# One causal mask product per bank over both of its diagonal blocks, in the attention of a four-block hybrid kernel

## The chip, the cores and the metric

The kernel runs on one core of one Trainium2 chip. The metric is the device time of one launch in microseconds, lower is better. Three runs of the kernel before are given, and one more execution was taken with the hardware profiler.

## The reference, cut to what matters

The reference is a chain of four residual blocks on an input of 4 sequences x 512 tokens x 256 features: a gated linear recurrence, a mixture of experts (16 experts, the best 2 of each token, and a shared one), a causal attention with 16 heads of 16 features, and the same mixture of experts again. The change is in the attention:

```python
x = x + attn_a(layernorm(x))
x = x + moe(layernorm(x))
x = x + attn_b(layernorm(x))      # the block that is changed
x = x + moe(layernorm(x))

def attn_b(x, wq, wk, wv, tau, nu):          # H = 16 heads, D = 16
    q, k, v = (l2norm(split_heads(x @ w.T)) for w in (wq, wk, wv))
    scores = einsum('bhqd,bhkd->bhqk', q, k) * tau
    scores = where(tril(ones(T, T)), scores, -inf)
    p = softmax(scores, axis=-1)
    return merge_heads(einsum('bhqk,bhkd->bhqd', p, v)) * nu
```

## The kernel before

The program is a sequence of stages, each with one instruction stream for each engine, and a barrier of all engines between them: the recurrence, `moe("m1", 0)`, `attention()`, `moe("m2", 1)`.

`attention()` works through 8 half-sequences `u` (a sequence, and 8 of its 16 heads). It is a software pipeline written out by hand: a loop over 143 slots `g`, and in each slot every engine does whatever is due, in the order in which the code lists it. A half occupies its offsets from 14u: the products for q, k and v in slots 0 to 3 (L1166 to L1168, `G_QKV`), norms on DVE and POOL (a Newton chain of small POOL operations, L1435 to L1440, started by DVE's first guess in slots 2 and 4), the turning of q and k through staging tiles `stq` and `stk` in slots 8, 9, 11 and 12 (L1261, `G_STT`), a first pass of scores in slots 14 to 24 (`G_X`), a second one in slots 29 to 40 (`G_S`), and the products with v from slot 32 on (L1310, `G_PV`). So three halves are in flight at a time. On TensorE the order within a slot is first pass, second pass, q/k/v, turning, outputs, other work, products with v.

The first pass (L1203) computes the scores with queries on the partitions, only to find the row maxima: `XB` is two banks, one for each head of a pair, and DVE's `tensor_reduce` (L1521) takes the negated maximum of each. TensorE waits for that before it writes the bank again (`c_max`). A bank holds `nh` heads of width `w = (qt+1)*128`: four of 128 for qt=0, two of 256 for qt=1 (slots 15 and 16 of a half), one of 384 for qt=2, one of 512 for qt=3. The second pass (L1230) computes the scores with keys on the partitions, for the three banks `SB`, and ScalarE's exponential (L1338) empties them to `pball`. Its `STEPS` take key block 0 (512 queries wide), key block 1 (384), and key blocks 2 and 3 together in one bank (256 and 128 wide; offsets 5, 6, 11 and 12 behind slot 28 of a half).

The two heads of a pair use rows 0 to 63 and 64 to 127 of TensorE's array (`rows_of`) and different banks. Scores that are to be masked get a product of an identity (`identb`, bf16) with a mask tile (`maskb` or `maskTb`, 128x128, zero or -1e30) added onto the 128 columns of the diagonal block, which uses the whole array. The line numbers L1209 and L1233 are those of the mask products; L1198 is the one mask product that covers a whole bank of four blocks, for qt=0, with the mask operand broadcast.

Two engines' orders matter near the end. In slot 134 TensorE does the three small rank products for the next stage (L654 to L656); DVE turns them into slots, and POOL then sends rows in slots 135 to 140, two indirect DMAs in each (L679), ahead of its last addition to `x_all` (L1457, slot 142). The barrier follows.

Of the kernel before, what the change touches and what calls it, by code (L numbers as in the profile page):

```python
# [16 lines left out]
P = 128  # L17
# [50 lines left out]
def hybrid_kernel(nc, x, mats_a, w_qkv, gate_w, w1, w2, vecs, b_out, tau, nu, sel, out):  # L68
    ctx = ExitStack()
    with ctx:  # L70
# [18 lines left out]
        identb = sb("identb", [P, P], BF16)  # L89
        maskb = sb("maskb", [P, P], BF16)  # L90
        maskTb = sb("maskTb", [P, P], BF16)
# [943 lines left out]
        def attention():  # L1035
            c_ctx = ExitStack()
            with c_ctx:
# [3 lines left out]
                SB, XB, PV, TB = banks[0:3], banks[3:5], banks[5], banks[6:8]  # L1041
# [13 lines left out]
                qT = [sbc(f"qT{i}", [P, HP, T], F32R) for i in range(3)]  # L1055
                kT = [sbc(f"kT{i}", [P, HP, T], F32R) for i in range(3)]
# [85 lines left out]
                with nc.Block() as block:  # L1142
# [12 lines left out]
                    def _(pe):  # L1155
# [21 lines left out]
                        def rows_of(h):  # L1177
                            return slice((h % 2) * 64, (h % 2) * 64 + 64)
# [4 lines left out]
                        for g in range(N_SLOT):  # L1183
                            for i, off in enumerate(G_X):
                                u = half(g, off)
                                if u is None:
                                    continue
                                if i == 0:
                                    pe.wait_ge(c_qT, TT * (u + 1))
                                    pe.wait_ge(c_kT, TT * (u + 1))  # L1190
                                two = (2 * i, 2 * i + 1)
                                if u or i:
                                    pe.wait_ge(c_max, NU * u + 2 * i)
                                qt, _, nh = UNITS[2 * i]
                                w = (qt + 1) * P
                                if qt == 0:
                                    for k in two:
                                        pe.matmul(XB[k % 2][:, :], identb[:, :], maskb[:, :].unsqueeze(1).broadcast_to([P, nh, P]),  # L1198
                                                  start=True, stop=False)
                                for j in range(nh):  # L1200
                                    for k in two:
                                        h = UNITS[k][1] + 2 * j
                                        last = pe.matmul(XB[k % 2][:, j * w:(j + 1) * w], qT[u % 3][rows_of(h), h // 2, qt * P:(qt + 1) * P],  # L1203
                                                         kT[u % 3][rows_of(h), h // 2, 0:w], start=(qt > 0), stop=(qt == 0 and j == nh - 1))
                                        if qt == 0 and j == nh - 1:
                                            last.then_inc(c_sc, 1)
                                    if qt > 0:
                                        for k in two:
                                            last = pe.matmul(XB[k % 2][:, (j + 1) * w - P:(j + 1) * w], identb[:, :], maskb[:, :],  # L1209
                                                             start=False, stop=True)  # L1210
                                            if j == nh - 1:
                                                last.then_inc(c_sc, 1)

                            for i, off in enumerate(G_S):
                                u = half(g, off)
                                if u is None:
                                    continue
                                if i == 0:
                                    pe.wait_ge(c_nmd, 32 * (u + 1))
                                v, pair_ = divmod(i, 2)  # L1220
                                grp, js = STEPS[v]
                                seq = [NS * HG * u + HG * v + 2 * pair_ + k for k in range(2)]
                                if seq[1] >= 3:
                                    pe.wait_ge(c_p, seq[1] - 2)
                                c = 0
                                for j in js:
                                    w = T - j * P
                                    for k in range(2):
                                        h = grp * HG + 2 * pair_ + k
                                        pe.matmul(SB[seq[k] % 3][:, c:c + w], kT[u % 3][rows_of(h), h // 2, j * P:(j + 1) * P],  # L1230
                                                  qT[u % 3][rows_of(h), h // 2, j * P:], start=True, stop=False)
                                    for k in range(2):
                                        last = pe.matmul(SB[seq[k] % 3][:, c:c + P], identb[:, :], maskTb[:, :], start=False, stop=True)  # L1233
                                        if j == js[-1]:
                                            last.then_inc(c_pT, 1)
                                    c += w

                            for t, off in enumerate(G_QKV):
                                u = half(g, off)
# [420 lines left out]
```

## Time and profile before

| | |
|---|---|
| median of three runs | 903.54 us (903.42 to 905.33) |
| the profiled execution | 909.62 us |
| its span, first to last instruction | 907.9 us |
| PE busy | 670.1 us (74%), 4036 matmuls |
| PE weight loads busy | 500.7 us (55%) |
| DVE busy | 513.7 us (57%) |
| ACT busy | 345.1 us (38%) |
| POOL busy | 304.7 us (34%) |
| mean granted TensorE clock | 0.823 of full speed |

A share of the span is an average over stages. The attention runs from about 378 to 735 us of the span. Matmuls are pipelined, so what one costs is read from start to start and not from its duration. In the timeline, neighbours of one kind are merged: "x2" is a pair of instructions, with the start of the first and the time to the end of the last.

### The profile page before, as it was taken

The page shows a single profiled execution, that of the slowest core. Times are in us where ns is not written, and L with a number is a line of the kernel's source. Part 1 is how long each engine was busy: PE and PEld are TensorE (multiplying, and loading weights), DVE is VectorE, ACT ScalarE, POOL GpSimd, SP SyncE. Part 2 cuts the span into 40 slices and gives each one's busy share as a digit, 9 for nine tenths or more (in the row PEclk, how much of TensorE's full clock was granted, in tenths as well). Part 3 has the DMA queues.
Part 4 walks back from the last instruction along what each step waited for, and adds up shares of the span by engine and source line. Part 5 has one row for each costly group of instructions (what it writes and reads, how often), then busy time and mean ns, then how long its engine had stood idle before and what let it go on. Part 6 is the DMA issues. An engine that isn't in the chain of part 4 may idle for free. (4 is left out here: it accounts for less than half of the span.)

```text
span 907.9 us, 13302 instructions
## 1 busy us (share of the span) xinstructions
PE 670.1 (74%) x4036; PEld 500.7 (55%) x4036; DVE 513.7 (57%) x1316; ACT 345.1 (38%) x687; POOL 304.7 (34%) x571
## 2 busy tenths in 40 slices
PE   0834936376999903588898999889899755799970
PEld 0734736376999903455455455546434355699960
DVE  3766664873544428475765747574655427644426
ACT  1660755111344302224546545555525320144420
POOL 2302103374255524341441514142410365045550
PEclk9976867577999966567999779979967777899995
DMA  6001005353444235244433324333100154344328
GB/s 246 1 0 47 1 0 123 89 188 106 134 142 129 71 137 176 93 141 141 159 123 131 105 95 141 108 127 107 36 1 1 36 134 148 99 142 141 105 76 283
DMA packets 76335, 96.78 MB, mean 107 GB/s; under 512 B 6668, under 2 KB 66284, under 8 KB 76012
## 3 DMA queue, kind: packets, MB, share of 16 engines
q1 hardware_dynamic: 33228, 38.97, 15.0%
q10 hardware_dynamic: 35360, 35.93, 11.8%
q0 software_dynamic: 7680, 21.05, 6.6%
q8 instruction: 35, 0.57, 0.3%
q14 instruction: 32, 0.26, 0.1%
HBM read 34.61 MB, written 61.18 MB: 106 GB/s over the span
## 5 line engine op out<-in xcount | busy, mean ns | idle before, releaser
L1521 DVE TENSOR_REDUCE nmx<-bank 128x1 f32<-128x512 f32 (+3 forms) x176 | 104.5, 635 | 64.3 <-PE bank L1209 51.9
L789 POOL DMA_INDIRECT ydst<-yo_m,idb_m x96 | 92.1, 959 | 129.1 <-ACT yo_m L840 84.8
L1338 ACT ACTIVATE pball<-bank 128x384 f32<-128x384 f32 (+1 forms) x192 | 90.5, 523 | 101.2 <-PE bank L1233 101.2
L1029 PE MATMUL bank<-w2m_m,uT_m 88*128 (+1 forms) x512 | 123.5, 385 | 0.0
L1029 PEld LDWEIGHTS bank<-w2m_m,uT_m 88*128 88x128 f32 x512 | 94.5, 195 | 10.9
L919 DVE SCALAR_TENSOR_TENSOR uu_m<-th_m,bank 128x352 f32<-128x352 f32 x64 | 33.3, 521 | 108.7 <-ACT th_m L834 108.6
L679 POOL DMA_INDIRECT xreg<-xnm,slot x64 | 63.6, 993 | 59.5 <-DVE slot L672 41.2
L834 ACT ACTIVATE th_m<-bank 128x352 f32<-128x352 f32 x64 | 29.6, 463 | 105.7 <-PE bank L999 105.7
L1203 PE MATMUL bank<-kT,qT 64*128 64x128 f32 (+3 forms) x256 | 55.8, 465 | 15.2 <-DVE nmx L1521 15.0
L999 PE MATMUL bank<-w1m,xgt_m 128*128 x384 | 65.2, 313 | 0.0
L1230 PE MATMUL bank<-qT,kT 64*128 64x128 f32 (+3 forms) x256 | 59.8, 463 | 4.1 <-ACT pball L1338 3.3
L840 ACT ACTIVATE yo_m<-bank 128x512 f32<-128x512 f32 x48 | 28.7, 597 | 80.3 <-PE bank L1029 80.3
L999 PEld LDWEIGHTS bank<-w1m,xgt_m 128*128 128x128 f32 x384 | 57.6, 190 | 0.1
L1203 PEld LDWEIGHTS bank<-kT,qT 64*128 64x128 f32 x256 | 26.0, 218 | 50.9 <-DVE nmx L1521 27.8
L1310 PE MATMUL bank<-pball,vx 128*32 128x128 f32 (+3 forms) x512 | 53.7, 524 | 0.2 <-ACT pball L1338 0.2
L1435 POOL TENSOR_TENSOR nrt<-nry 128x48 f32<-128x48 f32 x48 | 13.5, 282 | 105.6 <-DVE nry L1539 103.0
L1010 PE MATMUL bank<-ident,uu_m 128*88 128x128 f32 x256 | 40.4, 282 | 6.3 <-DVE uT_m L927 4.1
L927 DVE COPY uT_m<-bank 88x512 f32<-88x512 f32 x64 | 43.5, 680 | 2.0 <-PE bank L1010 2.0
L1230 PEld LDWEIGHTS bank<-qT,kT 64*128 64x128 f32 x256 | 26.7, 205 | 29.8 <-ACT pball L1338 15.6
L1569 DVE CAST kT<-bank 128x512 fp32r<-128x512 f32 x32 | 22.1, 689 | 35.6 <-PE bank L1261 35.4
L827 ACT ACTIVATE xgt_m<-bank 128x512 f32<-128x512 f32 x48 | 28.5, 593 | 34.3 <-PE bank L980 34.3
L1261 PE MATMUL bank<-ident,stq 128*128 128x128 f32 x128 | 24.3, 321 | 22.5 <-POOL stk L1449 22.4
(244 smaller groups left out, 1397.7 us busy)
## 6 DMA issues: line engine op xcount, KB each, us to landing
xreg<-zrow ACTq DMA_DIRECT2D x34, 1032.0 KB, 5.1
xg_m<-xreg SPq DMA_DIRECT2D x96, 129.0 KB, 2.1
w2m_m<-w SPq DMA_DIRECT2D x2, 2816.0 KB
pball<-ydst SPq DMA_DIRECT2D x16, 256.0 KB, 4.3
gy_m<-ydst SPq DMA_DIRECT2D x16, 256.0 KB, 4.3
w1m<-w SPq DMA_DIRECT2D x2, 1496.0 KB, 10.5
xreg<-zrow SPq DMA_DIRECT2D x16, 129.0 KB, 2.4
x_all<-x SPq DMA_DIRECT2D x4, 512.0 KB, 6.1
```

Of the source, the lines that this page charges most:

```text
L679: pool.indirect_dma_start(out=xreg[turn], out_offset=bass.IndirectOffsetOnAxis(ap=slot[k][:, t:t + 1], axis=0), in_=xm[:, t, :], in_offset ...
L789: pool.indirect_dma_start(out=ydst, out_offset=bass.IndirectOffsetOnAxis(ap=idb[p % NID][:, i:i + 1].bitcast(U32), axis=0), in_=yo[p % NY] ...
L919: dve.scalar_tensor_tensor(out=uu[i % 2][:, :], in0=th[i % 2][:, :], scalar=1.0, in1=eZ[i % 2][:, 0:2 * H], op0=ALU.add, op1=ALU.mult).the ...
L927: dve.tensor_copy(uT[i % 2][:, :, :, :].rearrange("p i m t -> p (i m t)"), eU[0:HB, :]).then_inc(m_uh, 1)
L999: ins = pe.matmul(eZ[i % 2][:, k * H:(k + 1) * H], rows, w1m[:, kk, cols], start=(kk == 0), stop=(kk == KD - 1))
L1010: ins = pe.transpose(eU[0:HB, (k * 2 + m) * P:(k * 2 + m + 1) * P], uu[i % 2][:, k * H + m * HB:k * H + (m + 1) * HB], ident[:, :])
L1029: ins = pe.matmul(eY[i % 2][:, k * D:(k + 1) * D], uT[i % 2][:, k, m, :], w2f[:, cols], start=(m == 0), stop=(m == 1))
L1203: last = pe.matmul(XB[k % 2][:, j * w:(j + 1) * w], qT[u % 3][rows_of(h), h // 2, qt * P:(qt + 1) * P], kT[u % 3][rows_of(h), h // 2, 0:w] ...
L1230: pe.matmul(SB[seq[k] % 3][:, c:c + w], kT[u % 3][rows_of(h), h // 2, j * P:(j + 1) * P], qT[u % 3][rows_of(h), h // 2, j * P:], start=Tru ...
L1310: last = pe.matmul(PV[i * VC:(i + 1) * VC, j * P:], vx[u % 3][:, j, grp * HG + i, :], pb[v % 2 * HG + i][:, c:c + w], start=(j == 0), stop ...
L1338: act.activation(pb[v % 2 * HG + 2 * pair_ + k][:, 0:w], SB[n % 3][:, 0:w], ACT.Exp).then_inc(c_p, 1)
L1521: dve.tensor_reduce(nmx[u % 2][:, h % 2, h // 2:h // 2 + nh, qt], XB[k % 2][:, 0:nh * (qt + 1) * P].rearrange("p (h w) -> p h w", h=nh), A ...
```

## The change

Where a bank holds two diagonal blocks (qt=1 in the first pass, key blocks 2 and 3 in the second), the kernel before masks each block by a product of its own, right behind that block's scores. Now the scores of both blocks are computed first, and then one product per bank adds the mask to both blocks, by an output of two separate runs of 128 columns and a mask operand that is broadcast. Only the first score product of a bank has `start=True`; the second is written with `start=False`, since a start in the same bank would make the mask replace the first block's scores instead of being added. Banks with one block (qt=2 and 3, key blocks 0 and 1) keep one mask product. The increments of `c_sc` and `c_pT` stay with each bank's last mask product, and the waits stay where they were.

```diff
-                                                         kT[u % 3][rows_of(h), h // 2, 0:w], start=(qt > 0), stop=(qt == 0 and j == nh - 1))
+                                                         kT[u % 3][rows_of(h), h // 2, 0:w], start=(qt > 0 and j == 0),
+                                                         stop=(qt == 0 and j == nh - 1))
                                         if qt == 0 and j == nh - 1:
                                             last.then_inc(c_sc, 1)
-                                    if qt > 0:
-                                        for k in two:
-                                            last = pe.matmul(XB[k % 2][:, (j + 1) * w - P:(j + 1) * w], identb[:, :], maskb[:, :],
-                                                             start=False, stop=True)
-                                            if j == nh - 1:
-                                                last.then_inc(c_sc, 1)
+                                if qt > 0:
+                                    for k in two:
+                                        ends = XB[k % 2][:, 0:nh * w].rearrange("p (n w) -> p n w", n=nh)[:, :, w - P:]
+                                        pe.matmul(ends, identb[:, :], maskb[:, :].unsqueeze(1).broadcast_to([P, nh, P]),
+                                                  start=False, stop=True).then_inc(c_sc, 1)
...
-                                                  qT[u % 3][rows_of(h), h // 2, j * P:], start=True, stop=False)
-                                    for k in range(2):
-                                        last = pe.matmul(SB[seq[k] % 3][:, c:c + P], identb[:, :], maskTb[:, :], start=False, stop=True)
-                                        if j == js[-1]:
-                                            last.then_inc(c_pT, 1)
+                                                  qT[u % 3][rows_of(h), h // 2, j * P:], start=(j == js[0]), stop=False)
                                     c += w
+                                nd = len(js)
+                                for k in range(2):
+                                    diag = SB[seq[k] % 3][:, :].rearrange("p (n q) -> p n q", n=2)[:, 0:nd, 0:P]
+                                    pe.matmul(diag, identb[:, :], maskTb[:, :].unsqueeze(1).broadcast_to([P, nd, P]),
+                                              start=False, stop=True).then_inc(c_pT, 1)
```

## Rows read from the trace of the kernel before

**Rows 1.** The page: busy time, share of the span and instructions of each engine.

```profile
PE 670.1 (74%) x4036; PEld 500.7 (55%) x4036; DVE 513.7 (57%) x1316; ACT 345.1 (38%) x687; POOL 304.7 (34%) x571
```

**Rows 2.** Windows: stretch and length; busy of PE, PEld, DVE, ACT, POOL; PEclk, DMA.

```profile
430.00:480.00 50.00, 44.70 (x335) 25.38 (x336) 36.47 (x86) 27.59 (x63) 21.07 (x64) 0.97 0.38 128
640.00:700.00 60.00, 55.56 (x363) 27.79 (x362) 32.11 (x72) 28.43 (x62) 9.52 (x22) 0.74 0.01 2
```

**Rows 3.** Waits of PE from 430 to 700 us: total us, times, longest.

```profile
PE bank L1203 <- DVE nmx L1521: 9.9, 13, 1.7
PE bank L1271 <- ACT qT L1360: 4.5, 6, 0.9
PE bank L1261 <- POOL stk L1449: 3.6, 10, 0.5
PE bank L1230 <- DMA qT<-nmT: 0.7, 1, 0.7
```

**Rows 4.** PE groups by form, 378 to 736 us: count, busy us, mean ns, idle before.

```profile
L1233 PE MATMUL bank<-maskTb,identb 128*128 128x128 bf16 x256 | 39.6, 241 | 0.0
L1209 PE MATMUL bank<-maskb,identb 128*128 128x128 bf16 x192 | 30.4, 246 | 0.0
L1203 PE MATMUL bank<-kT,qT 64*128 64x256 f32 x64 | 14.5, 450 | 2.9 <-DVE nmx L1521 2.9
L1230 PE MATMUL bank<-qT,kT 64*128 64x128 f32 x64 | 11.4, 352 | 0.0
```

**Rows 5.** PE timeline, first pass, qt=1, full clock: start, us, instructions, count.

```profile
548.29 0.39 PE L1203 MATMUL bank<-kT,qT 64*128 64x256 f32 x2
548.61 0.29 PE L1209 MATMUL bank<-maskb,identb 128*128 128x128 bf16 x2
548.83 0.38 PE L1203 MATMUL bank<-kT,qT 64*128 64x256 f32 x2
```

**Rows 6.** PE timeline, the same at half clock, in another half-sequence.

```profile
419.31 0.58 PE L1203 MATMUL bank<-kT,qT 64*128 64x256 f32 x2
419.82 0.40 PE L1209 MATMUL bank<-maskb,identb 128*128 128x128 bf16 x2
420.15 0.58 PE L1203 MATMUL bank<-kT,qT 64*128 64x256 f32 x2
```

**Rows 7.** PE timeline, first pass, qt=0: at half clock, then at full clock.

```profile
380.57 1.01 PE L1198 MATMUL bank<-maskb,identb 128*128 128x512 bf16 x2 [0.88 <-DVE kT L1569]
381.51 1.11 PE L1203 MATMUL bank<-kT,qT 64*128 64x128 f32 x8
382.56 0.69 PE L1166 MATMUL bank<-wqkv,xTh_c 128*128 128x384 f32 x1
...
453.51 0.61 PE L1198 MATMUL bank<-maskb,identb 128*128 128x512 bf16 x2
454.05 0.66 PE L1203 MATMUL bank<-kT,qT 64*128 64x128 f32 x8
454.64 0.45 PE L1166 MATMUL bank<-wqkv,xTh_c 128*128 128x384 f32 x1
```

**Rows 8.** PE timeline, slots 11 and 12: second pass, key blocks 2 and 3, turning.

```profile
447.21 0.39 PE L1230 MATMUL bank<-qT,kT 64*128 64x256 f32 x2
...
447.74 0.33 PE L1230 MATMUL bank<-qT,kT 64*128 64x128 f32 x2
448.00 0.28 PE L1233 MATMUL bank<-maskTb,identb 128*128 128x128 bf16 x2
448.50 0.66 PE L1261 MATMUL bank<-ident,stq 128*128 128x128 f32 x4 [0.21 <-POOL stk L1449]
...
451.09 0.66 PE L1261 MATMUL bank<-ident,stq 128*128 128x128 f32 x4 [0.50 <-POOL stk L1449]
```

**Rows 9.** PE timeline, first pass, slots 5 and 6 of one half.

```profile
592.58 0.44 PE L1203 MATMUL bank<-kT,qT 64*128 64x384 f32 x2
...
595.92 0.69 PE L1203 MATMUL bank<-kT,qT 64*128 64x384 f32 x2 [1.67 <-DVE nmx L1521]
```

**Rows 10.** PE timeline: the rank product of slot 134.

```profile
713.18 0.22 PE L656 MATMUL bank<-incl,onesb 128*128 128x16 bf16 x1
```

**Rows 11.** POOL timeline: first and last of twelve sends, and the last addition.

```profile
716.98 1.12 POOL L679 DMA_INDIRECT xreg<-xnm,slot  x1 [14.31 <-DVE slot L672]
...
731.69 0.96 POOL L679 DMA_INDIRECT xreg<-xnm,slot  x1 [0.30 <-issue]
732.67 0.73 POOL L1457 TENSOR_TENSOR x_all<-x_all,osum 128x256 f32<-128x256 f32 x1
```

## The prediction

> **What bounds the kernel now.** I read the page's engine line first, then the windows of the attention, then who TensorE waits for, then its groups by form, and at last the timeline around the instructions that the diff touches. Over the whole span TensorE is busy 74% [rows 1], which says little; in the attention it is 44.70 of 50 us in one stretch and 55.56 of 60 in another, while DVE, the next, has 36.47 and 32.11 [rows 2]. From 430 to 700 us TensorE waits for named work only some 23 us of 270: 9.9 us for DVE's maxima, 4.5 for ScalarE's copies of qT, 3.6 for POOL's staging tiles, 0.7 for a DMA, and smaller ones [rows 3]. So in most slots the attention goes at TensorE's pace, and what is taken from its stream comes back, unless the next slot starts with a wait for somebody else. The second thing to see is the clock: the granted mean is 0.97 in one stretch and 0.74 in the other [rows 2], a mixture of 1.2 and 2.4 GHz, so every price has two values.
>
> **How many places change.** The first pass has 64 products of width 256 [rows 4], four for each place (two heads, two blocks), so 16 places. The second pass has 64 products of width 128 [rows 4], two for each place, so 32 places. In each of the 48 places four mask products become two of double width: of 256 + 192 mask products [rows 4] 96 go. The columns streamed stay the same; what goes is two instructions and two weight loads a place, and one change from half-array products to full-array products and back.
>
> **Price of one place in the first pass, full clock.** Now a pair of score products takes 548.61 - 548.29 = 0.32 us from start to start, and the pair of mask products behind it 548.83 - 548.61 = 0.22 [rows 5]. A place holds this twice: 1.08. After the change the first pair still takes 0.32, which includes the way into the mask products. A second pair of scores directly behind the first is not in the trace at width 256. The nearest row is the run of eight at width 128: 454.64 - 454.05 = 0.59 for four pairs [rows 7]. One pair of 128 followed by masks takes 448.00 - 447.74 = 0.26 [rows 8], so each further pair adds (0.59 - 0.26)/3 = 0.11, twice the 0.053 us that 128 columns take at 2.4 GHz. For width 256 I add one more 0.053: 0.16. Bounds: 0.11, and 0.32 if nothing overlaps. The two wide mask products aren't in the trace either. The nearest are the two of width 512 with a broadcast mask, 454.05 - 453.51 = 0.54 [rows 7], and the two of width 128, 0.22. In between by columns: 0.22 + (0.54 - 0.22)/3 = 0.33. Sum after: 0.32 + 0.16 + 0.33 = 0.81, a gain of 0.27 us.
>
> **The same at half clock.** Now 0.51 for the scores and 0.33 for the masks [rows 6], twice: 1.68. Further pairs: 382.56 - 381.51 = 1.05 for eight of width 128 [rows 7]; one pair takes about 0.41 (0.51 less 0.107 for 128 columns at 1.2 GHz), so a further one 0.21, and 0.32 at width 256. Wide masks: (381.51 - 380.57 - 0.33)/3 = 0.20 more than 0.33 [rows 6, 7], so 0.53. After: 0.51 + 0.32 + 0.53 = 1.36, a gain of 0.32.
>
> **One place in the second pass.** At full clock now 447.74 - 447.21 = 0.53 for scores and masks of block 2 and 0.26 for the scores of block 3 [rows 8], and 0.22 for the last masks: 1.01. After: 0.32 + 0.11 + 0.33 = 0.76, so 0.25 to 0.27; I take 0.27 as in the first pass, and 0.32 at half clock. If all 48 places paid, with about a quarter at half clock, the gain would be 12 x 0.32 + 36 x 0.27 = 13.6 us. That is the ceiling.
>
> **Which places pay.** No wait is added and none is moved, and no DMA or queue is passed; the exponential and the maximum start earlier by what TensorE saves. A saving is lost where TensorE next waits for something that didn't depend on it.
> - First pass, slots 15 and 16 of a half. q/k/v products stand between and behind them, and DVE's first guess, which starts POOL's Newton chain, follows in the same slots, so the chain moves along. 15 of 16 pay: one is followed by the DMA wait of 0.7 us [rows 3]. Of these 6 are at half clock, by the 0.58 that their pairs show instead of 0.39 [rows 5, 6]. 6 x 0.32 + 9 x 0.27 = 4.3 us.
> - Second pass, offsets 5 and 6, 16 places. In the first six halves one of the two lies in front of a wait for DVE that started before it: [rows 9] is the clearest, where the maxima of slot 5 are late by 1.67 us because DVE does another stage's moments first; elsewhere the loop from slot 5's scores over DVE's two reductions to slot 6's bank is as long as the work between. So 6 of 12 pay, and all 4 of the last two halves, where the next thing is ScalarE's exponential, itself fed by these products. 10 places, 6 at half clock: 1.9 + 1.1 = 3.0 us.
> - Second pass, offsets 11 and 12, 16 places. Behind each TensorE waits for `stk`: 0.21 and 0.50 us [rows 8], and the wait was fixed by the slot before. In six halves I count these 12 at nothing, but for two where other work fills the gap (0.2 each). The seventh half turns nothing any more: 2 x 0.27. The eighth has its two behind slot 134; there the end is set by POOL, whose twelve sends run without a gap from 716.98 to 732.67 [rows 11], so they are worth nothing. 0.9 us.
> - What comes before slot 134 does reach the end: the rank product at 713.18 [rows 10] releases DVE's slots and these the first send at 716.98 [rows 11], and all behind the barrier follows.
>
> Sum: 4.3 + 3.0 + 0.9 = 8.2 us. The profiled execution took 909.62 us (span 907.9 and 1.7 around it), so it would take 901.4; against the median of 903.54 that is 895.3.
>
> **A page that speaks against it.** The merged product writes two runs of 128 columns that lie apart in the bank. No product of the trace shows such an output: the broadcast of [rows 7] is on the operand side, and its 0.27 us for 512 columns is 0.213 at 2.4 GHz and an overhead of 0.06, no more than others have. The Trainium skill, page "PSUM — Partial Sum Buffer", section "Specifications (TRN2)", says that any output pattern that isn't contiguous slows matmuls significantly, by cachelines of 8 bytes. It names no factor. The runs here are 512 bytes long, so I give that rule little.
>
> **Rivals.**
> 1. *Waits take all of the second pass* (13%). For it: DVE's waits are the largest [rows 3], and slot 8 starts with one in most halves. Against it: those are anchored at slot 7's own scores, which move. Then only the first pass pays: 903.5 - 4.3 = 899.2.
> 2. *The split output is slow* (6%). The mask products' columns would take longer by a factor f. A place streams 2 x 256 of them, 0.213 us at full and 0.427 at half clock. At f = 2 a paying place gains 0.27 - 0.21 = 0.06 or loses 0.43 - 0.32 = 0.11; for the 17 paying places at full and 12 at half clock that is 0.3 us lost, 903.8. It turns slower from f of about 2 on: at f = 3 it is 17 x 0.16 + 12 x 0.53 = 9.1 us more, 912.6. That the output is split into more instructions would look the same.
> 3. *The clock falls more often* (11%). [rows 9] shows how: after a wait of 1.67 us in full-speed work (0.44 for a pair) the next pair takes 0.69, the half-clock figure. The change takes work out of slots that already end in a wait, above all 11 and 12, where 0.21 and 0.50 [rows 8] become about 0.5 and 0.8. The price, from the same block of work: 0.54 us at full clock [rows 5], 0.84 at half [rows 6], so a stretch of 10 us at half clock loses about 10 x 0.30/0.84 = 3.6 us. One or two more give 898.9 to 902.5; from the third on the gain of 8.2 is spent and the kernel is slower: 906.1 with three.
> 4. *More pays than counted* (10%): a stretch of half clock less, or most of the 12 places of slots 11 and 12: 903.5 - 12 = 891.5, with 13.6 as the ceiling, 889.9.
>
> **How the numbers follow.** The forecast, 895.3, has 60%, with 892 to 898.5 as its own range (a further pair between 0.11 and 0.32 at full clock moves a place by 0.16 at most). The range that is to hold 8 in 10 reaches from 889.5 (rival 4) to 902.0 (rival 1 and the nearer half of rival 3). A measurement of this kernel can tell about 0.2% from no change, so faster means under 901.7 and slower over 905.4. Faster: 60 + 10 + 11 of rival 1 + 2 of rival 3 = 83%. Same: 2 of rival 1 + 3 of rival 2 + 4 of rival 3 = 9%. Slower: 3 of rival 2 + 5 of rival 3 = 8%.
>
> **What the profile after would show.** The two mask lines have 192 (second pass) and 160 (first pass) products, 64 and 32 of them of double width. At qt=1 there is a run of four score products that takes 0.48 us and then masks of 0.33 at full clock. TensorE's waits for `stk` and for DVE's maxima grow by 4 to 5 us in total. The first send comes some 8 us earlier, and the stage behind the barrier keeps its length. A wide pair of masks over 0.5 us at full clock would prove rival 2; a granted clock in the attention clearly under the 0.97 and 0.74 of these stretches rival 3.

## The result and the profile after

The kernel after took 883.01 us (median of 4 runs, 878.65 to 885.34) against 904.43 us before (4 runs): ratio 0.975, 95% interval 0.971 to 0.980. A second set gave 0.977 (0.975 to 0.979). That is 21 us, where 8.2 were forecast; the time lies under the range. The profiled execution after took 882.70 us, span 881.0. (The ratios leave out a run that lies over 1.5% above the fastest of its kernel, while means and sums of clock use every run: of the experiments below, the 0.983 of s_late_only is that of 4 of 11 runs, where all 11 give 0.993, and the 0.997 of before_scores_twice that of 6 of 12, where all 12 give 1.003.)

The engine line of the page, beside [rows 1]: 96 products fewer, and DVE, ACT and POOL have the same work as before.

```profile
PE 632.8 (72%) x3940; PEld 481.1 (55%) x3940; DVE 513.2 (58%) x1316; ACT 344.0 (39%) x687; POOL 304.3 (35%) x571
```

The products by form, 375 to 709 us of the span after, beside [rows 4]: count, busy us and mean ns. L1236 and L1211 are the mask products of the second and the first pass.

```profile
L1236 PE MATMUL bank<-maskTb,identb 128*128 128x128 bf16 x128 | 18.8, 231 | 0.0
L1236 PE MATMUL bank<-maskTb,identb 128*128 128x256 bf16 x64 | 13.0, 286 | 0.0
L1211 PE MATMUL bank<-maskb,identb 128*128 128x128 bf16 x128 | 18.6, 228 | 0.0
L1211 PE MATMUL bank<-maskb,identb 128*128 128x256 bf16 x32 | 7.1, 311 | 0.0
```

So there are 192 and 160, with 64 and 32 wide ones, as foreseen. One place of the first pass in the timeline after, at half clock and at full clock, beside [rows 6] and [rows 5]:

```profile
415.58 0.80 PE L1203 MATMUL bank<-kT,qT 64*128 64x256 f32 x4
416.31 0.61 PE L1211 MATMUL bank<-maskb,identb 128*128 128x256 bf16 x2
416.85 0.79 PE L1230 MATMUL bank<-qT,kT 64*128 64x512 f32 x2
...
459.87 0.51 PE L1203 MATMUL bank<-kT,qT 64*128 64x256 f32 x4
460.30 0.39 PE L1211 MATMUL bank<-maskb,identb 128*128 128x256 bf16 x2
460.62 0.51 PE L1230 MATMUL bank<-qT,kT 64*128 64x512 f32 x2
```

Four scores take 0.43 us at full clock and 0.73 at half, the two wide masks 0.32 and 0.54. A place takes 0.75 and 1.27 us instead of 1.07 (548.29 to 549.36 in the timeline before) and 1.68, so it gives 0.32 and 0.41, not the 0.27 and 0.32 of the sum. A place of the second pass gives 0.31 at full clock (0.91 us before, 0.61 after, where a turning product follows).

Waits of PE over the whole attention (columns as in [rows 3]), before from 378 to 736 us, then after from 375 to 709. The 270 us of [rows 3] hold more of the work in the faster kernel, so they can't be set side by side.

```profile
PE bank L1203 <- DVE nmx L1521: 15.0, 18, 1.7
PE bank L1261 <- POOL stk L1449: 7.2, 13, 1.5
...
PE bank L1203 <- DVE nmx L1522: 20.4, 24, 2.0
PE bank L1262 <- POOL stk L1450: 8.1, 12, 1.8
```

The waits for the maxima and for `stk` grew by 5.4 and 0.9 us: the saving that is lost there. Now the windows (columns as in [rows 2]), from 430 to 700 us, first of the kernel before, then of the one after, and then both over the whole attention:

```profile
430.00:700.00 270.00, 246.84 (x1730) 138.90 (x1729) 167.31 (x383) 142.31 (x317) 83.21 (x239) 0.87 0.28 95
```

```profile
430.00:700.00 270.00, 231.69 (x1748) 130.36 (x1746) 175.42 (x411) 150.77 (x336) 87.84 (x237) 0.94 0.28 96
```

```profile
380.57:735.40 354.83, 307.90 (x2051) 174.32 (x2051) 211.60 (x489) 169.37 (x375) 111.33 (x298) 0.83 0.28 95
```

```profile
377.16:708.63 331.47, 275.94 (x1955) 159.36 (x1956) 211.12 (x489) 168.74 (x375) 110.94 (x298) 0.89 0.30 102
```

The granted clock is the surprise: 0.87 and 0.94. With two levels only, 1.2 and 2.4 GHz, that is 270 x 2 x 0.13 = 70 us and 32 us at 1.2 GHz; over the whole attention, the same work on both sides, 0.83 and 0.89 are some 121 and 73 us. At the end, POOL's twelve sends keep their length and move as a block, beside [rows 11], and the next stage starts behind them:

```profile
690.19 1.12 POOL L679 DMA_INDIRECT xreg<-xnm,slot  x1 [12.14 <-DVE slot L672]
...
704.91 0.96 POOL L679 DMA_INDIRECT xreg<-xnm,slot  x1 [0.30 <-issue]
```

```profile
708.63 4.45 PE L999 MATMUL bank<-w1m,xt 128*128 128x176 f32 x16 [13.13 <-DVEq L1623]
```

From there to the end the two spans agree: 907.9 - 735.4 = 172.5 us before and 881.0 - 708.6 = 172.4 after. Of the 26.9 us between the spans, 3.4 came before the attention's first score (380.57 against 377.16), in stages that the change doesn't touch. The other 23.4 are inside the attention.

### The profile page after: what moved, and what is told of

Its sections match the earlier page's. It is cut to its first block and busy times, and to the rows that moved or that the text cites. A ratio compares the mean times of both kernels' runs of the same rounds, so it can differ in the third digit from the quotient of the medians.

```text
span 881.0 us, 13110 instructions
## 1 busy us (share of the span) xinstructions
PE 632.8 (72%) x3940; PEld 481.1 (55%) x3940; DVE 513.2 (58%) x1316; ACT 344.0 (39%) x687; POOL 304.3 (35%) x571
## 5 line engine op out<-in xcount | busy, mean ns | idle before, releaser
L1203 PE MATMUL bank<-kT,qT 64*128 64x128 f32 (+3 forms) x256 | 47.6, 424 | 20.5 <-DVE nmx L1522 20.4
L1203 PEld LDWEIGHTS bank<-kT,qT 64*128 64x128 f32 x256 | 23.7, 212 | 51.9 <-DVE nmx L1522 37.0
L1311 PE MATMUL bank<-pball,vx 128*32 128x128 f32 (+3 forms) x512 | 49.3, 485 | 0.2
L1230 PE MATMUL bank<-qT,kT 64*128 64x128 f32 (+3 forms) x256 | 46.1, 398 | 4.2 <-ACT pball L1339 3.1
L980 PE MATMUL bank<-ident,xg_m 128*128 128x128 f32 x192 | 30.0, 279 | 14.4 <-DMA xg_m<-xreg 14.4
```

What stands on the lines that cost most here:

```text
L980: ins = pe.transpose(eX[:, (k * KD + kk) * P:(k * KD + kk + 1) * P], xg[p % NX][:, k, kk * P:(kk + 1) * P], ident[:, :])
L1311: last = pe.matmul(PV[i * VC:(i + 1) * VC, j * P:], vx[u % 3][:, j, grp * HG + i, :], pb[v % 2 * HG + i][:, c:c + w], start=(j == 0), stop ...
```

## A measure for the experiments: how long a run spent at 1.2 GHz

Each run lists its span and mean granted clock, so 2 x (1 - clock) x span is its time at 1.2 GHz. Over the 58 different runs of the kernel before it goes from 285 to 327 us, 313 on average, with 896.9 to 910.2 us of time; a line through them has a slope of 0.27 us for each us at 1.2 GHz, and its points scatter by 1.3 us around it. This lets a kernel's difference be split in two: what the clock gave (0.27 times the difference in time at 1.2 GHz), and what is left "at equal clock". The 58 runs were taken in four sets on four chips, and the sets agree (means of 905.6 to 906.9 us, 311 to 316 us at 1.2 GHz), so a chip of its own explains nothing here.

The slope is the weak point of this split: it differs between kernels (0.2 to 0.5 in sets of four runs). A place of the kernel before, without a wait in it, takes 1.07 us at 2.4 GHz and 1.68 at 1.2, which is 0.61/1.68 = 0.36 for each us at 1.2 GHz. With 0.36 the last column would read -7 and -8 for after, -4 for wide_twice, +8 for before_twice and -17 to -18 for scores_first. So it is good to some 2 us where the clock differs little, and to some 4 where it differs by 40 us.

The traces give the price without a slope. Between every fourth of ScalarE's 192 exponentials the attention falls into 48 pieces, and 27 of them ran at 2.4 GHz from end to end in the profiles of before and of after. There the kernel after is 6.4 us shorter; in the two profiles of the kernel after such pieces agree within 0.03 us each. If the 21 others gave as much each, the price would be 11 us (an estimate). In such pieces wide_twice is 2.6 us shorter than before (27 pieces) and before_twice 3.9 us longer (29).

| kernel | runs | ratio (95%) | mean us | us at 1.2 GHz, mean and extremes | at equal clock |
|---|---|---|---|---|---|
| before | 58 | | 906.2 | 313 (285 to 327) | |
| after, two sets | 4, 5 | 0.975, 0.977 | 882.5, 885.3 | 267, 276 (258 to 289) | -11, -10 |
| x_only | 4 | 0.990 (0.983 to 0.996) | 895.4 | 293 (285 to 301) | -5 |
| s_only | 4 | 0.986 (0.977 to 0.994) | 892.4 | 291 (279 to 301) | -8 |
| order_only | 4 | 0.979 (0.971 to 0.987) | 888.6 | 285 (264 to 305) | -10 |
| wide_twice | 4 | 0.984 (0.978 to 0.990) | 891.5 | 282 (281 to 285) | -6 |
| s_late_only | 11 | 0.983 (0.978 to 0.988) | 899.5 | 297 (268 to 314) | -2 |
| before_twice | 10 | 0.995 (0.992 to 0.999) | 900.5 | 274 (263 to 287) | +5 |
| before_scores_twice | 12 | 0.997 (0.993 to 1.000) | 909.3 | 299 (271 to 323) | +7 |
| filler | 4 | 0.984 (0.978 to 0.989) | 890.8 | 293 (278 to 301) | -10 |
| last_slots | 11 | 0.992 (0.989 to 0.994) | 899.1 | 299 (274 to 316) | -3 |
| first_slots | 6 | 0.974 (0.972 to 0.977) | 882.8 | 260 (244 to 269) | -9 |
| scores_first, two sets | 4, 6 | 0.973, 0.970 | 880.5, 879.0 | 289, 287 (267 to 305) | -19, -20 |

## The experiments

**x_only and s_only: one pass at a time.** The first keeps the old second pass, the second the old first pass.

```diff
 # x_only: the diff's hunk in the first pass alone; s_only: its hunk in the second pass alone
-                                                         ..., start=(qt > 0), ...)
+                                                         ..., start=(qt > 0 and j == 0), ...)
...
-                                                  qT[u % 3][rows_of(h), h // 2, j * P:], start=True, stop=False)
+                                                  qT[u % 3][rows_of(h), h // 2, j * P:], start=(j == js[0]), stop=False)
```

> The change in the first pass alone (16 of 48 places). In the profile after, a place takes 0.75 us at full clock and 1.27 at half, 0.33 and 0.41 less than before. Theory P (price alone: what a place takes less, at the places that pay, and nothing else): 15 places, 9 x 0.33 + 6 x 0.41 = 5.4 us, so a ratio of 0.994, 899 us. Theory C (the change also keeps the clock up, in the attention, in proportion to the places changed): about half of the whole 21 us, ratio 0.988, and less time at 1.2 GHz between 430 and 700 us than the 68 us of before.

> The change in the second pass alone (32 of 48 places). Theory P: the 14 places that I count as paying, about 5 us, ratio 0.9945, 899.5 us. Theory C: about half of the 21 us, ratio 0.988. Rival W (my list of places lost to waits was wrong, and all 32 pay): 32 x 0.33 = 10.6 us or more, ratio 0.988, but then with the clock of before: the clock has to be read in the profile to tell C from W.

Measured: 0.990 and 0.986. The intervals are too wide to tell the theories apart: that of x_only holds both ratios, that of s_only C's and W's and ends beside P's. The clock tells more. At equal clock they give 5 and 8 us, 13 together, against 10 to 11 for the whole change: within the error of the split the price adds up. On top each took some 20 us of 1.2 GHz away, about half of what both together did. That goes against P and W, which have the clock of before; theory C, price and clock together, fits.

**order_only: is it the product or the order?** A mask product for each block, but behind both blocks' scores.

```diff
-                                        pe.matmul(ends, identb[:, :], maskb[:, :].unsqueeze(1).broadcast_to([P, nh, P]),
-                                                  start=False, stop=True).then_inc(c_sc, 1)
+                                        for j in range(nh):
+                                            last = pe.matmul(XB[k % 2][:, (j + 1) * w - P:(j + 1) * w], identb[:, :], maskb[:, :],
+                                                             start=False, stop=(j == nh - 1))
+                                        last.then_inc(c_sc, 1)
```

> The order of the change (both blocks' scores first, the second without a start), but a mask product of its own for each block: four narrow ones for a place instead of two wide ones, so no instruction goes away, only the switch between half-array and full-array products. Theory S (the switch is what cost): a place takes the 0.75 us of the change, ratio as after, 0.975 to 0.98. Rival I (the number of products costs, 0.11 us each): four masks take 0.43 instead of 0.32, a place 0.86, the ratio about halfway, 0.985 to 0.99.

Its timeline at full clock, one place of the first pass:

```profile
459.79 0.50 PE L1203 MATMUL bank<-kT,qT 64*128 64x256 f32 x4
460.23 0.40 PE L1211 MATMUL bank<-maskb,identb 128*128 128x128 bf16 x4
460.56 0.50 PE L1231 MATMUL bank<-qT,kT 64*128 64x512 f32 x2
```

Four narrow masks take 0.33 us, two wide ones 0.32; the place takes 0.76 us (0.75 after). The merged product, the headline of the change, is worth nothing here, and less than 0.01 us a place in the second pass too. Only the first two places of the attention, at 1.2 GHz with a q/k/v product behind them, take 1.10 us in this run and 0.99 in the one after. Nearly all of the price is in the order: one way into the full-array products and back is saved for each place. Theory S holds. The ratio, 0.979, agrees, and so do the 10 us at equal clock.

The scores are fp32 and the masks bf16, so the change of type could be what costs. The timeline after, at full clock, tells the two apart:

```profile
461.06 0.29 PE L1236 MATMUL bank<-maskTb,identb 128*128 128x128 bf16 x2
461.16 0.42 PE L1166 MATMUL bank<-wqkv,xTh_c 128*128 128x384 f32 x1
...
461.95 0.34 PE L1167 MATMUL bank<-wqkv,xTl_c 128*128 128x384 f32 x1
462.12 0.34 PE L1168 MATMUL bank<-wqkv,xTh_c 128*128 128x384 f32 x1
462.39 0.44 PE L1203 MATMUL bank<-kT,qT 64*128 64x384 f32 x2
462.77 0.29 PE L1211 MATMUL bank<-maskb,identb 128*128 128x128 bf16 x2
462.98 0.44 PE L1230 MATMUL bank<-qT,kT 64*128 64x384 f32 x2
```

From a pair of bf16 masks to a full-array fp32 product it is 461.16 - 461.06 = 0.10 us, to half-array scores 462.98 - 462.77 = 0.21. A full-array fp32 product takes 0.17 before one of its kind and 462.39 - 462.12 = 0.27 before half-array scores of the same type. The way out is alike: the last of the four pairs of [rows 7] takes 0.20 us before the full-array fp32 product behind it, a pair in their middle 0.11. So some 0.1 us goes with each way, whatever the type.

**wide_twice: give TensorE the time back.** The kernel after, with each wide mask product issued twice.

```diff
-                                        pe.matmul(ends, identb[:, :], maskb[:, :].unsqueeze(1).broadcast_to([P, nh, P]),
-                                                  start=False, stop=True).then_inc(c_sc, 1)
+                                        for r_ in range(nh):
+                                            last = pe.matmul(ends, identb[:, :], maskb[:, :].unsqueeze(1).broadcast_to([P, nh, P]),
+                                                             start=False, stop=(r_ == nh - 1))
+                                        last.then_inc(c_sc, 1)
```

> The kernel after, with each wide mask product issued twice (the mask is added twice, -2e30 instead of -1e30, which computes the same). A place takes 0.21 us more at full clock and 0.43 more at half: 0.97 and 1.70, nearly the 1.08 and 1.68 of before, with TensorE's whole array busy in the time that was given back. Theory P: 29 paying places gain 17 x 0.11 - 12 x 0.02 = 1.6 us against before, 902.8 us, ratio 0.998. Theory C, if the clock is held up by how densely the array is fed: the clock stays as after (some 32 us at 1.2 GHz between 430 and 700 us instead of 68), and that alone is worth some 12 us, ratio 0.985.

```profile
454.87 0.50 PE L1203 MATMUL bank<-kT,qT 64*128 64x256 f32 x4 [1.41 <-DVE nmx L1526]
455.30 0.61 PE L1212 MATMUL bank<-maskb,identb 128*128 128x256 bf16 x4
455.84 0.50 PE L1232 MATMUL bank<-qT,kT 64*128 64x512 f32 x2
```

A place takes 0.97 us, as planned, and still the kernel is 0.984 of before. Price alone would have been 0.998, and 1.6 us; at equal clock it gives 6 (4 with the slope of 0.36), so a few us of this may be the split's error. All four runs lie at 281 to 285 us at 1.2 GHz, where before has 313 on average. A large part of the gain has nothing to do with what a place takes.

**before_twice: the same in the order of before.** This separates the clock from the change altogether: nothing is taken out, 192 products are added.

```diff
-                                            last = pe.matmul(XB[k % 2][:, (j + 1) * w - P:(j + 1) * w], identb[:, :], maskb[:, :],
-                                                             start=False, stop=True)
+                                            for r_ in range(nh):
+                                                last = pe.matmul(XB[k % 2][:, (j + 1) * w - P:(j + 1) * w], identb[:, :], maskb[:, :],
+                                                                 start=False, stop=(r_ == nh - 1))
```

> The kernel before, in its own order, with each narrow mask product of the 48 two-block places issued twice (computes the same). Four more full-array products of 128 columns a place: 0.22 us at full clock, 0.43 at half. Theory P (price alone): at the 29 paying places 17 x 0.22 + 12 x 0.43 = 8.9 us more than before, ratio 1.010. Theory D (more full-array products hold TensorE's clock up, whatever the order): the clock gives that back, ratio 1.000 or less, and the mean granted clock lies clearly above the 0.822 to 0.836 that runs of the kernel before show.

```profile
497.93 0.38 PE L1203 MATMUL bank<-kT,qT 64*128 64x256 f32 x2
498.24 0.40 PE L1210 MATMUL bank<-maskb,identb 128*128 128x128 bf16 x4
498.57 0.39 PE L1203 MATMUL bank<-kT,qT 64*128 64x256 f32 x2
498.88 0.40 PE L1210 MATMUL bank<-maskb,identb 128*128 128x128 bf16 x4
499.21 0.50 PE L1231 MATMUL bank<-qT,kT 64*128 64x512 f32 x2
```

A place is longer, 1.28 us instead of 1.07, and the kernel is faster, 0.995. All ten runs have 263 to 287 us at 1.2 GHz, where 58 runs of before have 285 to 327. At equal clock it is 5 us slower (8 with the slope of 0.36), where the price says 8.9. More work made the kernel faster, by the clock alone.

**before_scores_twice: does any work do it?** As before_twice, but with the half-array score products of these places issued twice.

```diff
+                                    if nh == 2:
+                                        for k in two:
+                                            h = UNITS[k][1] + 2 * j
+                                            pe.matmul(XB[k % 2][:, j * w:(j + 1) * w], qT[u % 3][rows_of(h), h // 2, qt * P:(qt + 1) * P],
+                                                      kT[u % 3][rows_of(h), h // 2, 0:w], start=True, stop=True)
```

> The kernel before with each half-array score product of the 48 two-block places issued twice (the first result is overwritten by the second, so it computes the same). A further pair takes 0.11 us at width 256 and 0.05 at 128 at full clock, so 0.22 us a place in the first pass and 0.16 in the second, double at half clock: 29 paying places, some 7 us, about what before_twice added in full-array products (it measured 5 us at equal clock, but 274 us at 1.2 GHz a run instead of 313). Theory F (full-array products hold the clock up): here it stays at some 313 us, ratio 1.008. Rival G (any further work of TensorE does it): 275 us, ratio 0.995 to 1.0, as with before_twice.

Measured: 299 us at 1.2 GHz on average, and wide apart, from 271 to 323; at equal clock 7 us more. Over all twelve runs the kernel is 3 us slower than before. The expectation had a further pair of width 128 too cheap: the trace shows 0.11 us for it (448.00 - 447.63 = 0.37 for two pairs, 0.26 for one), not 0.05. Neither 313 nor 275. Half-array work pushed the clock up less, and less reliably, than full-array work of about the same length. Half-array work does something too, so theory F in its strict form falls.

**filler: is it the idle stretches?** The kernel after, with two wide products ahead of 12 waits for `stk`.

```diff
+                                first = t_use("sttq", u, t, c_qT, TT * u + t + 1)
+                                if u >= 2 and t >= 2:
+                                    for _ in range(2):
+                                        pe.matmul(first[:, :], identb[:, :], maskb[:, :].unsqueeze(1).broadcast_to([P, 4, P]),
+                                                  start=True, stop=True)
                                 pe.wait_ge(c_st, 2 * (TT * u + t + 1))
```

> The kernel after, with two full-array products of 512 columns (0.54 us together at full clock, 0.94 at half) into the bank that the turned q takes next, ahead of each of the 12 waits for stk in slots 11 and 12 that the second pass's places stand in front of; their result is overwritten. The waits there are 0.5 and 0.8 us at full clock, so the fillers fit in. Theory D (idle stretches of TensorE bring the clock down): fewer us at 1.2 GHz between 430 and 700 us than the 32 of after, and 0 to 5 us faster than after. Rival (these waits do not decide the clock): the same clock, and 0 to 3 us slower than after, ratio 0.976 to 0.980.

Measured: 0.984, 890.8 us and 293 us at 1.2 GHz, both worse than after (884 and 272), while at equal clock nothing was lost. Neither theory named this. Filling these 12 waits, with full-array work even, didn't help the clock, so theory D falls for them. The larger waits for DVE's maxima, 18.1 us in this profile, were left as they are, and no run fills those.

**s_late_only: the list of paying places.** The change only where I had counted nearly nothing, offsets 11 and 12.

```diff
+                                if grp == 1:
+                                    # as after: both blocks' scores, then one wide mask product per bank
+                                else:
+                                    # as before
```

> The change in the second pass's offsets 11 and 12 alone (16 places, in front of the waits for stk and behind slot 134). My list of paying places: 0.9 us, ratio 0.999. Rival W (they pay after all): 16 x 0.33 = 5 us, ratio 0.994. Theory C as a rival: a gain by the clock without a paying place, ratio under 0.995 with a mean clock over 0.836.

The rows of slots 11 and 12, beside [rows 8]:

```profile
446.37 0.39 PE L1237 MATMUL bank<-maskTb,identb 128*128 128x256 bf16 x2
447.29 0.66 PE L1276 MATMUL bank<-ident,stq 128*128 128x128 f32 x4 [0.52 <-POOL stk L1464]
...
449.88 0.66 PE L1276 MATMUL bank<-ident,stq 128*128 128x128 f32 x4 [0.81 <-POOL stk L1464]
```

The waits were 0.21 and 0.50 and are 0.52 and 0.81: each of these two places' 0.3 us went into the wait behind it. At equal clock the 16 places give 2 us, where the list says 0.9 and rival W 5; within the error of the split that fits the list better. Yet four of the eleven runs took 888 to 894 us, with 268 to 285 us at 1.2 GHz; the other seven took 902.8 to 905.4, with 301 to 314. One program, two groups of runs, 13 us apart, told apart by the clock.

**last_slots and first_slots: where the clock's part sits.** The change from slot 112 on alone, and up to it alone.

```diff
+                                if g >= 8 * NSL:          # first_slots: g < 8 * NSL
+                                    # as after
+                                else:
+                                    # as before
```

> The change from slot 112 on alone: the places of the last half-sequence's first pass and of the last two's second pass from there on (10 of 48 places, 8 of them paying, 0.33 to 0.41 us each, 2 to 3 us). In the profile before, the stretch from slot 112 to 126 holds one spell of 24 us at 1.2 GHz, in the one after none. Theory L (the work of a stretch decides its own clock): the spell goes away with these places alone; at about 0.3 us a us that is 5 to 7 us more, ratio 0.991 to 0.993 and 285 to 295 us at 1.2 GHz in a whole run instead of 312. Rival A (the spell depends on how the stretches before it fall against the chip's windows, or on luck): the direct 2 to 3 us only, ratio 0.997, about 312 us at 1.2 GHz.

> The complement: the change in slots 0 to 111 alone (38 places, about 21 of them paying, some 7 us). Theory L: the long spell behind slot 112 stays, so of the 45 us at 1.2 GHz that the whole change takes away some 25 stay, ratio about 0.984 to 0.987. Rival A: the spell can go here as well, ratio about 0.978 to 0.982.

> The kernel after once more, on the chip and beside the runs of before that the others have, for the split between clock and work. From four runs each: 0.975, and 258 to 272 us at 1.2 GHz a run against 285 to 327 before. At equal time at 1.2 GHz it should be some 10 us under the kernel before.

The 36 us behind slot 112 (columns as in [rows 2]) in the profiles of before, after, last_slots, filler and after_again, in this order:

```profile
659.00:695.00 36.00, 34.67 (x215) 16.84 (x211) 16.55 (x34) 14.90 (x31) 3.16 (x6) 0.67 0.00 1
```

```profile
643.00:679.00 36.00, 30.18 (x259) 15.05 (x251) 24.38 (x58) 20.04 (x42) 3.89 (x7) 0.99 0.01 2
```

```profile
659.00:695.00 36.00, 30.16 (x246) 15.10 (x249) 23.99 (x56) 19.68 (x42) 3.90 (x7) 0.94 0.01 2
```

```profile
645.00:681.00 36.00, 32.97 (x223) 15.88 (x221) 19.49 (x43) 16.36 (x34) 3.17 (x6) 0.72 0.01 2
```

```profile
640.00:676.00 36.00, 33.59 (x227) 16.09 (x225) 20.61 (x47) 16.83 (x35) 3.17 (x6) 0.72 0.01 2
```

The clock is 0.99 in one profile of the kernel after and 0.72 in the other, in the same program from the same slot on, with 259 and 227 products done in 36 us. So the stretch's own work doesn't decide its clock; theory L falls in its strict form, although the ratio of last_slots, 0.992, is the one that it named. Rival A's 0.997 and 312 us weren't met there, and first_slots, with 0.974, lies under the ranges of both. The change moves how often the clock is high: last_slots went from 313 to 299 us at 1.2 GHz with 10 places, first_slots to 260 with 38, as low as the whole change.

**scores_first: carry the order further.** Since the order is what pays, in slots where both passes are due all scores go first, then all masks.

```diff
-                                        pe.matmul(ends, identb[:, :], maskb[:, :].unsqueeze(1).broadcast_to([P, nh, P]),
-                                                  start=False, stop=True).then_inc(c_sc, 1)
+                                        later.append((ends, nh))
...
+                                for ends, nh in later:      # behind the second pass's scores, ahead of its masks
+                                    pe.matmul(ends, identb[:, :], maskb[:, :].unsqueeze(1).broadcast_to([P, nh, P]),
+                                              start=False, stop=True).then_inc(c_sc, 1)
+                                later = []
```

> The kernel after, and in slots in which both passes are due all score products of both first, then all mask products. Theory S (the switch between half-array and full-array products costs, not the masks): each of some 65 such slots loses a switch there and back, 0.2 to 0.3 us at full clock, so 13 to 20 us of TensorE's stream; since the first pass's maxima start later by a pair of scores, and waits for them take part of it, I expect 6 to 12 us under the kernel after, ratio 0.963 to 0.970 against before. Rival: waits for DVE's maxima eat all of it, ratio as after, 0.976.

> The kernel with all scores of a slot ahead of its masks once more, beside the kernel after on the same chip. It had 880.8 us and 284 to 292 us at 1.2 GHz, so at equal clock 8 us less than after. Expected: 1 to 6 us under the kernel after, by how often the clock falls in either.

```profile
459.24 0.44 PE L1204 MATMUL bank<-kT,qT 64*128 64x384 f32 x2
459.52 0.34 PE L1230 MATMUL bank<-qT,kT 64*128 64x384 f32 x2
459.79 0.28 PE L1234 MATMUL bank<-maskb,identb 128*128 128x128 bf16 x2
459.91 0.28 PE L1240 MATMUL bank<-maskTb,identb 128*128 128x128 bf16 x2
460.00 0.42 PE L1166 MATMUL bank<-wqkv,xTh_c 128*128 128x384 f32 x1
```

Such a slot's scores and masks take 0.76 us instead of 1.06 (462.39 to 463.45 in the timeline after). This version beats both kernels: ratios 0.973 and 0.970 (0.967 to 0.974), and on one chip a median of 879.75 us beside 885.05 for after, with intervals that don't touch. At equal clock it is 19 to 20 us under before, 9 under after; but it spends 288 us at 1.2 GHz where after spends 272, which takes 4 of these back. The first expectation missed, since it had no term for that: 2 us under after instead of 6 to 12, and 0.973 instead of 0.963 to 0.970. The second, 1 to 6 us, was met with 5.

## Why the prediction was wrong, point by point

- **What bounds the attention: right.** The saving came out of TensorE's stream, the sends moved as a block, the next stage kept its length.
- **The price of a place: mis-sized.** "I add one more 0.053: 0.16" for a further pair of width 256 was the step. The trace shows four scores in 0.43 us, so a further pair takes 0.43 - 0.32 = 0.11, its columns at 2.4 GHz. The 0.11 at width 128 was read rightly (taken singly, the pairs of [rows 7] start 0.16, 0.11 and 0.11 us apart), but it is the same at 256: the overhead of a narrow pair doesn't come on top of a wide one's columns. The place gives 0.32 and 0.41 us instead of 0.27 and 0.32; over 17 and 12 places that is 10.4 us instead of 8.2. The runs at equal clock say 10 to 11 (7 to 8 with the slope of 0.36), the pieces at full clock 11. With this term right the forecast would have been 893 us, still 10 over the measurement.
- **The list of paying places: held as far as tested.** s_late_only shows the waits taking it at two places, and 2 us for its 16 places where the list has 0.9. The rest of the list was tested only in sum: x_only gives 5 us at equal clock (listed 4.3, or 5.3 at the measured price), s_only 8 (listed 3.9, or 5).
- **The cause of the price: half right.** I had two things that go, instructions and the switch. order_only shows that only the switch costs, but for 0.11 us at each of two places. Why the switch costs is not shown.
- **The split output: rival 2 fell.** Its 256 columns in two runs cost as much as two narrow products. The Trainium skill, page "PSUM — Partial Sum Buffer", section "Specifications (TRN2)", says that any pattern which isn't contiguous slows matmuls significantly. This isn't borne out here for runs of 128 columns: 0.32 us for two wide products with a gap, 0.33 for four without.
- **The clock: the step that failed.** The sum of 8.2 us has no term for the clock; it was put at nothing without a reason, and left to rivals 3 and 4. Rival 3 had it fall more often, because the waits grow. The waits for the maxima and for `stk` grew by 6.3 us, somewhat more than the 4 to 5 foreseen, and the time at 1.2 GHz went down, from 313 to 267 and 276 us, worth 41 x 0.27 = 11 us, half of the result (15 us with the slope of 0.36). Rival 4 had "a stretch of half clock less" as a stroke of luck; it came in both sets, and eight of the nine runs spent less time at 1.2 GHz than any of the 58 of before. The ceiling of 13.6 us was no ceiling, since it counted nothing for the clock. The forecast took the clock as given and only the places as variable, in a stage where a third of the time is at 1.2 GHz (121 of 355 us).
- **Shown and not shown.** That the clock's part is real and separate from the price is shown by before_twice and wide_twice. Why the clock stays up is open: full-array work helps more than half-array work, filling 12 of the waits doesn't help, and one program's runs can differ by 20 us at 1.2 GHz in one stretch. No run here varies how a stretch lies against the chip's own decisions.

## What to carry to other kernels

Where products on half the array and on the whole array alternate, count the alternations and not the products: put all of one kind first, and merge instructions only if that is free. In a stage that runs partly at 1.2 GHz, read the time at that level from each run's clock and span beside the time, compare kernels at equal clock, and keep a few us of range on both sides for it. A gain that comes by the clock is real but can go with the next edit, as filler shows.

## What was not expected of the hardware

- Adding 192 full-array products to the kernel before made it faster (0.995, interval 0.992 to 0.999), with 274 us at 1.2 GHz instead of 313.
- A further pair of half-array products of width 256 takes 0.11 us at full clock, just its columns, although each has a weight load of its own; one of width 128 takes 0.11 us as well, twice its columns.
- Two products of 256 columns and four of 128 take the same, 0.32 and 0.33 us; the way from half-array products to full-array ones and back costs 0.31 us at full clock (1.07 against 0.76 in order_only) and 0.41 at half. Some 0.1 us goes with each way where both products are fp32, too.
- The same stretch of one program, 36 us from slot 112 on, ran at a granted clock of 0.99 in one execution and 0.72 in another, while pieces that ran at 2.4 GHz in both repeat within 0.03 us.
